# One fixed tile for each expert, its weights loaded before the routing is known

**Profiler page.** One profiled execution on the slowest core, in us unless ns is written; L12 is line 12 of the kernel. 1 busy time (PEld: TensorE's weight loads), 2 busy tenths in 40 slices (PEclk: granted clock), 3 DMA queues, 4 the chain that ended last, 5 costly groups with the idle time before them and its releaser, 6 DMA issues.

```text
span 669.6 us, 8447 instructions
## 1 busy us (share of the span) xinstructions
PE 565.9 (85%) x2746; PEld 451.9 (67%) x2746; DVE 377.2 (56%) x807; ACT 206.6 (31%) x409; POOL 86.5 (13%) x99
## 2 busy tenths in 40 slices
PE   5886398989989256788886869999999999999996
PEld 4744297989989133345442748888888888888885
DVE  4969201010111378787673647676766776777675
ACT  4742032222222115554544421222222222222221
POOL 5000441222230571211100100000000000000000
PEclk9998599999999657997889879999999999999999
DMA  9313627575660120000020043433333333333431
GB/s 306 137 64 149 244 56 249 171 237 199 218 213 12 37 58 10 9 8 9 10 78 0 1 110 103 115 113 110 110 110 110 110 110 110 110 110 110 113 106 64
DMA packets 28038, 71.87 MB, mean 107 GB/s; under 512 B 5100, under 2 KB 16556, under 8 KB 26994
## 3 DMA queue, kind: packets, MB, share of 16 engines
q1 hardware_dynamic: 22386, 64.01, 30.0%
q0 software_dynamic: 2496, 4.67, 3.0%
q10 hardware_dynamic: 3136, 2.95, 1.3%
HBM read 62.88 MB, written 7.48 MB: 105 GB/s over the span
## 4 chain that ended last, share of the span: by engine, by line
PE 69%; DVE 18%; DMA 4%; issue 4%; ACT 4%; SPq 0%; DVEq 0%; POOL 0%; ACTq 0%; POOLq 0%
PE bank L944 26%; PE bank L955 13%; PE bank L740 9%; PE bank L751 9%; DVE mxs L1493 3%; PE bank L830 2%; DVE qs L1484 2%; PE bank L802 2%; PE bank L813 1%; DMA xs<-rows_x,rowi 1%; ACT qs L1125 1%; DMA X<-in_x 1%; DVE qs L1509 1%; DVE X L1467 1%; PE bank L849 1%
## 5 line engine op out<-in xcount | busy, mean ns | idle before, releaser
L944 PE MATMUL bank<-xts,pws 128*128 128x512 f32 x792 | 190.4, 389 | 2.9 <-DVE sg L1629 2.9
L944 PEld LDWEIGHTS bank<-xts,pws 128*128 128x128 f32 x792 | 148.5, 188 | 34.4 <-DVE sg L1629 3.7
L955 PE MATMUL bank<-its,pws 128*128 128x512 f32 x396 | 100.5, 389 | 0.6 <-DVE its L1638 0.6
L955 PEld LDWEIGHTS bank<-its,pws 128*128 128x128 f32 x396 | 74.3, 188 | 16.4 <-DVE its L1638 1.0
L740 PE MATMUL bank<-xsT,ew 128*128 128x192 f32 x352 | 74.3, 337 | 8.0 <-DVE xsT L1441 8.0
L1096 ACT ACTIVATE hh<-bank,ew 128x192 f32<-128x192 f32 x88 | 37.0, 421 | 117.5 <-PE bank L740 117.5
L751 PE MATMUL bank<-hh,ew 128*128 128x192 f32 x352 | 72.4, 330 | 0.0
L1588 DVE TENSOR_TENSOR pws<-pw,pws 128x768 fp32r<-128x768 f32 x33 | 31.6, 958 | 65.6 <-ACT pws L1179 65.5
L1179 ACT ACTIVATE pws<-pw 128x768 fp32r<-128x768 f32 x33 | 27.9, 846 | 129.8 <-DMA pw<-in_pairs 129.8
L740 PEld LDWEIGHTS bank<-xsT,ew 128*128 128x128 f32 x352 | 61.1, 196 | 9.5 <-issue 5.0
L1204 ACT ACTIVATE sg<-bank 128x512 f32<-128x512 f32 x66 | 38.9, 591 | 75.5 <-PE bank L944 75.5
(11 more groups left out here) (229 smaller groups left out, 561.6 us busy)
## 6 DMA issues: line engine op xcount, KB each, us to landing
ew<-in_experts SPq DMA_DIRECT2D x8, 2822.5 KB, 10.9
wb<-rwT_d SPq DMA_DIRECT2D x66, 256.0 KB, 4.2
pw<-in_pairs SPq DMA_DIRECT2D x33, 384.0 KB, 3.3
slot_y<-yg SPq DMA_DIRECT2D x1, 3456.0 KB, 13.5
slot_y<-ys ACTq DMA_DIRECT2D x16, 96.0 KB, 5.4
xs<-rows SPq DMA_DIRECT2D x12, 96.0 KB, 11.3
rows_x<-XN SPq DMA_DIRECT2D x2, 512.0 KB, 3.1
qs<-qs SPq DMA_DIRECT2D x8, 128.0 KB, 2.3
```

Source lines behind the costliest of these rows:

```text
L944: mm = pe.matmul(bank[4 + 2 * n + h][:, :], pws[a][:, w, at:at + P], xts[x][:, k, h * HALF:(h + 1) * HALF], start=(k == 0 and (a, x) == PA ...
L955: mm = pe.matmul(bank[2 * n + h][:, :], pws[a][:, w, at:at + P], its[x][h][:], start=False, stop=stop and (a, x) == PASSES[-1], skip_group ...
```

**Timings so far.**

- time, median of 3 runs: 672.72 us
- profiled execution: 671.42 us, span 669.6 us
- busy: PE / weight loads / DVE / ACT / POOL: 85% / 67% / 56% / 31% / 13%
- DMA in 0 to 17 us: 307 GB/s, engines 94% busy
- 17 to 37.8 us (first attention): 106 GB/s, 30%
- 50.9 to 68.2 us (routing): 169 GB/s, 43%; granted clock 0.82
- 68.2 to 77.4 us: 374 GB/s, 97%; PE not busy, clock 0.50
- 77.4 to 218.8 us (four expert steps): 35.8, 34.6, 36.1, 34.9 us; clock 0.93, 1.00, 0.95, 1.00
- first expert weights: two loads of 2822.5 KB, issued from 59.87 us
- zeros to slot_y: 3456 KB, issued at 10.66 us, 13.5 us to landing

**Computes.**

```python
x = x + L0_xattn(layernorm(x), ctx, ctx, WQ, WK, WV)        # causal, per sample
xn = layernorm(layernorm(x)) * ln_g + ln_b
probs = softmax(xn @ gate_W + gate_b)                       # 8 experts
tw = sigmoid(relu(xn @ tpW1 + tpb1) @ tpW2 + tpb2)
eff_k = clip(round(tw.sum(-1)), 1, 2)                       # 1 or 2 experts for a token
topp, topi = top_k(probs, 2)                                # masked by eff_k, normalised
for e in range(8):                                          # hidden width 1408
    out += w[:, e] * (gelu(xn @ Wi[e] + bi[e]) @ Wo[e] + bo[e])
x = x + out
x = x + L1_xattn(...)                                       # 32 heads, 8 key groups
x = x + L1_ffn(...)                                         # 64 experts, top 8, and a shared one
```

**Modification.**

- Tile t (t < 8) always belongs to expert t. Rows beyond an expert's 192 go to extra tiles from tile 8 on. So at least four pairs of tiles run. Slots come from the count by a comparison and a jump; the expert numbers and the count of tiles are worked out after rowi.
- The weights of experts 0 and 1 are loaded by SyncE right after the other constant weights. For this ew is moved by 384 elements, clear of the first attention's tiles.
- SyncE waits for all of x before it issues the second part of the constants and all that stands behind it. The zeros to slot_y and the store of rows_x stand behind the two weight loads.
- Ranks come from three operations on the logits (a difference, a comparison with a threshold that settles ties, a sum) instead of five on the probabilities. Some operations for the weights of the sum stand later: the normalising behind the marks, the rest behind the expert numbers.
- GpSimd waits for the sixth mark (rowi) where it waited for the seventh; SyncE, ScalarE and TensorE wait for the seventh, now that of the expert numbers, before the first step.

```diff
--- before.py
+++ after.py
@@ -33,14 +33,14 @@
 SC = 2
 CH = SLOTS // SC
 CUT = [(at, CH) for at in range(0, SLOTS, CH)]
-NP = ((T * TOPK + E * (SLOTS - 1)) // SLOTS + 1) // 2
+NP = ((T * TOPK + E - 1 + E * (SLOTS - 1)) // SLOTS + 1) // 2
 NT = 2 * NP
 NH = NT * SC
 GATE = TP + E
 HROWS = 97
 LOGITS = E + TOPK
-MIN_PAIRS = -(-T // (2 * SLOTS))
-CNT = -(-T // SLOTS)
+MIN_PAIRS = E // 2
+CNT = -(-T // SLOTS) - 1
 WO_AT = KC * HID
 BI_AT = WO_AT + HC * D
 BO_AT = BI_AT + HC
...
@@ -104,9 +109,12 @@
     c[:, C_ROW:C_ROW + GPC] = (p[:, None] // HD) % GPC == np.arange(GPC)
     c[:, C_JCOL:C_JCOL + GH] = (p[:, None] // GPC) % GH == np.arange(GH)
     c[:, C_RCOL:C_RCOL + GPC] = p[:, None] % GPC == np.arange(GPC)
-    c[:, C_LOW:C_LOW + E * E] = np.tril(np.ones((E, E)), -1).reshape(-1)
-    c[:, C_FILL:C_FILL + CNT] = SLOTS * np.arange(CNT)
-    c[:, C_TILE:C_TILE + NT] = np.arange(NT)
+    c[:, C_THR:C_THR + E * E] = np.tril(np.full((E, E), -TINY), -1).reshape(-1)
+    c[:, C_FILL:C_FILL + CNT] = SLOTS * (1 + np.arange(CNT))
+    c[:, C_TILE:C_TILE + NT] = np.arange(NT) - E
+    c[:, C_STATIC:C_STATIC + NT] = np.where(np.arange(NT) < E, np.arange(NT), 0)
+    c[:, C_SLOT:C_SLOT + E] = SLOTS * np.arange(E)
+    c[:, C_LESS:C_LESS + E] = -1.0
     c[:, C_CHUNK:C_CHUNK + NH] = np.arange(NH)
     c[:, C_LANE:C_LANE + CH] = np.arange(CH)
     c[:, C_TOKEN:C_TOKEN + B] = np.arange(B) * P
...
@@ -371,6 +380,7 @@
             xsT = [scoped(scope, f"xsT{w}", [P, KC, SLOTS]) for w in range(2)]
             yT = [scoped(scope, f"yT{w}", [P, KC, SLOTS]) for w in range(2)]
             ys = [scoped(scope, f"ys{w}", [P, SC, D]) for w in range(2)]
+            scoped(scope, "apart", [P, 384])
             ew = scoped(scope, "ew", [P, 2, WROW])
         pw = sb("pw", [P, 3, 3 * D])
         with ExitStack() as scope:
...
@@ -403,6 +413,7 @@
             sp.dma_start(wq[:], WQ).then_inc(s_wa, 16)
             sp.dma_start(X[:, 0:2, :], rows_in[:, 0:2]).then_inc(s_x, 16)
             sp.dma_start(X[:, 2:B, :], rows_in[:, 2:B]).then_inc(s_xr, 16)
+            sp.wait_ge(s_xr, 16)
             sp.dma_start(cst[:, C_FIRST:C_END], const[:, C_FIRST:C_END]).then_inc(s_rest, 16)
             for dst, src in (
                 (gbcol[:], ln_cols),
...
@@ -423,6 +434,11 @@
             ):
                 sp.dma_start(dst, src).then_inc(s_wb, 16)
 
+            for w in range(2):
+                sp.wait_ge(f_ys[w], F_YS - SC)
+                sp.dma_start(ew[:, w, :], experts[w]).then_inc(f_ld[w], 16)
+                sp.sem_inc(f_ld[w], 16 * SC)
+
             sp.wait_ge(r_ms, 1)
             zeros = yg[1][:, 0:1, :].to_broadcast([P, NT * SLOTS // P, D])
             sp.dma_start(slot_y.rearrange("(n p) d -> p n d", p=P), zeros).then_inc(r_rows, 16)
...
@@ -432,23 +448,18 @@
                 sp.dma_start(rows_x.rearrange("(b p) d -> p b d", p=P)[:, half], XN[:, half, :]).then_inc(r_rows, 16)
 
 
-            sp.wait_ge(r_mark, 4)
-
-            def load_tile(i, w, first=False):
+            sp.wait_ge(r_mark, 7)
+
+            def load_tile(i, w):
                 sp.wait_ge(f_ys[w], F_YS * (i + 1) - SC)
                 e = sp.value_load(eidi[0:1, bass.ds(2 * i + w, 1)], min_val=0, max_val=E - 1)
                 sp.dma_start(ew[:, w, :], experts[bass.ds(e, 1)].rearrange("o p n -> (o p) n")).then_inc(f_ld[w], 16)
-                if first:
-                    sp.sem_inc(f_ld[w], 16 * SC)
-                else:
-                    sp.wait_ge(f_xs, F_XS * (2 * i + w - 1))
-                    for s in range(SC):
-                        sp.dma_start(xs[w][:, s, :], rows[:, bass.ds((2 * i + w) * SC + s, 1), :]
-                                     .rearrange("p o d -> p (o d)")).then_inc(f_ld[w], 16)
+                sp.wait_ge(f_xs, F_XS * (2 * i + w - 1))
+                for s in range(SC):
+                    sp.dma_start(xs[w][:, s, :], rows[:, bass.ds((2 * i + w) * SC + s, 1), :]
+                                 .rearrange("p o d -> p (o d)")).then_inc(f_ld[w], 16)
 
             pairs_used = sp.value_load(used[0:1, 0:1], min_val=MIN_PAIRS, max_val=NP)
-            load_tile(0, 0, True)
-            load_tile(0, 1, True)
             with sp.Fori(1, NP) as i:
                 with sp.If(i < pairs_used):
                     load_tile(i, 0)
...
@@ -530,7 +543,7 @@
             pool.wait_ge(b_set, 3 * SETS + 1)
 
             pool.wait_ge(r_rows, 48)
-            pool.wait_ge(r_mark, 7)
+            pool.wait_ge(r_mark, 6)
             for w in range(2):
                 for s in range(SC):
                     c = w * SC + s
...
@@ -708,7 +722,7 @@
                                    wvT1[:, k, :], start=(k == 0), stop=(k == KC - 1))
             mm.then_inc(k_v, 1)
             for k in range(TOPK):
-                pe.wait_ge(r_mark, 5 + k)
+                pe.wait_ge(r_mark, 4 + k)
                 for b in range(B):
                     mm = pe.matmul(bank[7][0:CH, 0:2 * NH], lane[:, k, b, :],
                                    coded[:, k, b].rearrange("p t n -> p (t n)"),
...
@@ -726,7 +740,6 @@
                     if c == 0:
                         pe.wait_ge(f_ld[w], F_LD * (i + 1))
                         pe.wait_ge(f_ts[1 - w], i + 1 + w)
-                        pe.wait_ge(r_mark, 7)
                         pe.wait_ge(f_xf[w], F_XS)
                         for s, (at, n) in enumerate(CUT):
                             for k in range(KC):
...
@@ -1341,20 +1354,14 @@
             step(dve.tensor_reduce(r1[:], z10[:, :, 0:E], AX_X, ALU.max))
             dve.tensor_tensor(z8[:], z10[:, :, 0:E], over(r1[:].unsqueeze(2), [P, B, E]), ALU.subtract)\
                 .then_inc(r_mark, 1)
+            mine = over(z10[:, :, 0:E].unsqueeze(3), [P, B, E, E])
+            other = over(z10[:, :, 0:E].unsqueeze(2), [P, B, E, E])
+            step(dve.tensor_tensor(cmp8[:], other, mine, ALU.subtract))
+            below = cst[:, C_THR:C_THR + E * E].rearrange("p (e f) -> p e f", f=E)
+            step(dve.tensor_tensor(cmp8[:], cmp8[:], over(below.unsqueeze(1), [P, B, E, E]), ALU.is_gt))
+            step(dve.tensor_reduce(rank8[:], cmp8[:], AX_X, ALU.add))
+
             dve.wait_ge(r_e, 2)
-            step(dve.tensor_reduce(r1[:], p8[:], AX_X, ALU.add))
-            step(dve.reciprocal(r1[:], r1[:]))
-            step(dve.tensor_tensor(p8[:], p8[:], over(r1[:].unsqueeze(2), [P, B, E]), ALU.mult))
-
-            mine = over(p8[:].unsqueeze(3), [P, B, E, E])
-            other = over(p8[:].unsqueeze(2), [P, B, E, E])
-            several([dve.tensor_tensor(cmp8[:], other, mine, ALU.is_gt),
-                     dve.tensor_tensor(eq8[:], other, mine, ALU.is_equal)])
-            low = cst[:, C_LOW:C_LOW + E * E].rearrange("p (e f) -> p e f", f=E)
-            step(dve.tensor_tensor(eq8[:], eq8[:], over(low.unsqueeze(1), [P, B, E, E]), ALU.mult))
-            step(dve.tensor_tensor(cmp8[:], cmp8[:], eq8[:], ALU.add))
-            step(dve.tensor_reduce(rank8[:], cmp8[:], AX_X, ALU.add))
-
             step(dve.tensor_scalar(e2[:], e2[:], 1.0, None, ALU.add))
             step(dve.reciprocal(e2[:], e2[:]))
             step(dve.tensor_tensor(two[:], e2[:, :, 0], e2[:, :, 1], ALU.add))
...
@@ -1366,32 +1373,27 @@
             step(dve.tensor_tensor(m01[:, :, 1:B + 1].rearrange("p e b -> p b e"), mk[:, 0], mk[:, 1], ALU.add))
             dve.engine_nop().then_inc(r_mark, 1)
 
-            several(dve.tensor_tensor(t8[:, k], mk[:, k], p8[:], ALU.mult) for k in range(TOPK))
             step(dve.tensor_scalar(two[:], two[:], -SKIP, SKIP, ALU.mult, ALU.add))
+            step(dve.tensor_reduce(r1[:], p8[:], AX_X, ALU.add))
+            step(dve.reciprocal(r1[:], r1[:]))
+            step(dve.tensor_tensor(p8[:], p8[:], over(r1[:].unsqueeze(2), [P, B, E]), ALU.mult))
 
             dve.wait_ge(r_p, 1)
-            dve.wait_ge(r_ms, 4)
+            dve.wait_ge(r_ms, 7)
             step(dve.tensor_tensor_scan(before[:].rearrange("p e b -> p (e b)"), cst[:, C_RUN:C_RUN + E * (B + 1)],
                                         bank[5][:, 0:E * (B + 1)], 0.0, ALU.mult, ALU.add))
-            step(dve.tensor_tensor(fill[:], over(before[:, :, B:B + 1], [P, E, CNT]),
-                                   over(cst[:, C_FILL:C_FILL + CNT].unsqueeze(1), [P, E, CNT]), ALU.is_gt))
-            step(dve.tensor_reduce(ntE[:], fill[:], AX_X, ALU.add))
-            step(dve.tensor_tensor_scan(cum[:], cst[:, C_ONES:C_ONES + E], ntE[:], 0.0, ALU.mult, ALU.add))
-            firsts = cst[:, C_TILE:C_TILE + NT].rearrange("p (n w) -> p n w", w=2)[:, :, 0]
             dve.wait_ge(r_p, 2)
-            several([dve.tensor_tensor(eid[:], over(cum[:].unsqueeze(1), [P, NT, E]),
-                                       over(cst[:, C_TILE:C_TILE + NT].unsqueeze(2), [P, NT, E]), ALU.is_le),
-                     dve.tensor_tensor(inuse[:], over(cum[:, E - 1:E], [P, NP]), firsts, ALU.is_gt),
-                     dve.tensor_tensor(base[:], cum[:], ntE[:], ALU.subtract)])
```

(64 more changed lines are left out.)

**Estimate beforehand.** Only what comes before the first xsT, at 78.46 us, could give time; the expert steps are TensorE's and stay four. 5.4 + 0.8, about 6.2 us, gave 666.5 us, range 662.5 to 670.

**Effect.** Run time went down by 1.0%.

With 20 executions of each kernel, the change took 670.24 us in the median (664.09 to 677.78) and the kernel before 676.96 us (670.60 to 681.77). The ratio is 0.9897, with a 95% interval of 0.9865 to 0.9929: 1.0% faster, or 7.0 us of 676.96 (4.8 to 9.1 by the interval). The prediction started from the 672.72 us of the first three runs; its 666.5 us is a ratio of 0.9908 to that.

What follows compares the result with a forecast made beforehand.

Steps and rivals of the forecast that it cites:

- The main cause: Before the first expert step: the gather of xs lasts 9.20 us sharing DMA engines with two weight loads; xsT 5.4 us earlier.
- The shorter ranking gives almost nothing: In the routing before the scan: counting matmuls stand behind the key matmuls on TensorE, so at most 0.4 us comes free.
- Slots and row numbers: From the scan to s8: 2.5 us becomes an estimated 1.7 without expert numbers; rowi about 1.25 us earlier, near 64.5.
- DVE is then the last: Between rowi and first xsT: expert numbers, sum weights, keys and L rows end near 72.6; xsT starts near 73.
- The gather: Before the first expert step: alone on the DMA engines after rowi near 64.5, the gather ends near 69.
- x lands 0.8 us sooner: At the start: x lands after 8.09 us among constants and zeros that now wait for it; an estimated 0.8 us less.
- The sum: Whole kernel: 5.4 + 0.8, about 6.2 us gained; TensorE's clock in the expert steps may give or take 2.
- the two outcomes that were given 0.44 and 0.52: Whole kernel's time: faster by over 1%, chance 0.44, or within 1%, chance 0.52.
- The way to the other side that was named: Expert steps: shifted work makes TensorE run at half clock some 14 us more, losing 7 us; slower had chance 0.04.

**Why the prediction was right, and where it was not.**

**The main cause, shown.** The gain that the traces show comes from one thing: the first gather of rows no longer shares the DMA engines with the two loads of expert weights of 2.8 MB each. In the kernel before, the gathers took 7.0 to 9.2 us from issue to landing, the DMA engines were 97% busy from 68.2 to 77.4 us, and TensorE stood still in that stretch. It was the rows it waited for and not the weights themselves: the loads were issued from 59.87 us, and the first had landed 9.3 us later, near 69.2, while the rows landed at 77.41 (size of each load, us from issue to landing):

```profile
ew<-in_experts SPq DMA_DIRECT2D x2, 2822.5 KB, 9.3
```

With the weights loaded beside the first attention the gathers took 2.6 to 3.2 us, and the first expert step got its input 5.72 us sooner after the logits (24.72 us instead of 30.44). With those loads alone moved in the old kernel, the stretch was 24.10 us and the time 0.9900 of before (0.9821 to 0.9978), against 0.9897 for the whole change; with everything but the early loads the stretch was 30.59 us. The old kernel can load early only because, with this routing, experts 0 and 1 own its first two tiles; the fixed tiles make that so for every routing. The Trainium skill, "DMA: Bandwidth & Descriptors", section "Issuing engines are not separate DMA queues", says that transfers issued by different engines run on the same 16 DMA engines and interleave; the trace agrees: a gather issued by GpSimd took 9.20 us beside loads issued by SyncE, and 2.88 us without them.

**The shorter ranking gives almost nothing: right, its bound a little too low.** The prediction allowed it at most 0.4 us, because the matmuls that count the marks stand behind the key matmuls on TensorE. It measured 0.57 us: the scan starts 7.17 us after the logits instead of 7.74, and DVE waits 1.61 us for those matmuls.

**Slots and row numbers: right, a little under-sized.** The prediction had rowi (the row numbers for the gather) 1.25 us earlier; it came 1.38 us earlier. But an earlier rowi was worth little by itself: with the new routing and the loads put back behind it, the gather still ran beside the weights, and the first step's input came 30.59 us after the logits with the wait for x and 29.47 us without, against 30.44 and 30.51 us in two traces of the kernel before. The times were 0.9939 (0.9894 to 0.9985) and 1.0024 (0.9981 to 1.0068) of before.

**DVE is then the last: right.** The prediction let xsT, the first step's input, start 8.5 us after rowi, behind the expert numbers, the weights of the sum, the keys and the L rows; it was 8.57 us from start to start. With the seven operations for the weights of the sum put behind the expert loop, xsT came 1.59 us sooner in the one trace of that kernel. This is where the routing's gain went: the change takes operations out from in front of rowi and puts 3.16 us of such work between rowi and the keys. The old order with only the loads moved was 0.62 us quicker in this stretch.

**The gather: mechanism right, size off, without effect.** The prediction had the gather's end 4.5 us after rowi. In the old kernel with early loads it was 73.38 - 68.03 = 5.35 us: 2.47 us passed until GpSimd started the second of the two gathers that a tile needs, which it issues one behind the other, and that gather took 2.88 us. In the change DVE ends later and hides that.

**x lands 0.8 us sooner: the step that failed.** The prediction took the landing of x, 8.09 us, to be set by the constants and zeros moved beside it. The zeros were not beside it: they were issued at 10.66 us, and x had landed at 2.10 + 8.09 = 10.19. In the two traces of the change it took 9.04 and 8.89 us, and in two other kernels with the same order of loads 6.85 and 6.86; in four traces without the wait it was 7.80 to 8.80. So no gain is shown. In the first trace of the change the DMA engines were busy for only 0.16 of the microsecond from 10 to 11 us, and x was there at 11.14 (start and end, length, busy us by engine, granted clock, DMA share, GB/s):

```profile
8.00:10.00 2.00, 2.00 (x10) 1.78 (x9) 0.90 (x3) 1.14 (x3) 0.65 (x4) 1.00 0.83 294
10.00:11.00 1.00, 1.00 (x6) 0.74 (x4) 0.00 (x0) 0.00 (x0) 0.00 (x0) 1.00 0.16 54
```

So at its end x was not waiting for bandwidth, and clearing other loads out of its way could not help there. The semaphore that x sets on landing is raised in sixteen steps, and the trace has the time of each: here thirteen came by 9.31 us, the last three at 10.22, 10.52 and 11.14. In the second trace of the change the last two came at 10.06 and 10.99, and in the two traces with an early x all sixteen by 8.96. So a few parts of the load were late; why they were stays open.

**The sum.** The prediction's 6.2 us was 5.4 for the stretch and 0.8 for x. The stretch measured 5.7; x showed no gain. The measured total, 7.0 us, has an interval of 4.8 to 9.1, in which 5.7 lies; traces show nothing that would account for the remaining 1.3 us. That 6.2 comes so close to 7.0 is thus in part luck. The clock of TensorE moves single runs by more than the 2 us that the prediction allowed it: in two traces of the change the time from the first xsT to the end was 600.7 and 589.7 us. The predicted 666.5 us was measured from 672.72; the 20 runs put the kernel before at 676.96 and the change at 670.24, a quarter of a microsecond above the end of the range (670.0), while the ratio, 0.9897, is close to the predicted 0.9908. A gain of 1.03% with an interval of 0.7 to 1.35 lies on the line between the two outcomes that were given 0.44 and 0.52, so it decides nothing between them. The way to the other side that was named, 14 us more at half clock in the expert steps, came at most in part: from 78.9 to 220 us the change was granted 0.95 in one trace and 0.98 in the other, two traces of the kernel before 0.98 and 0.97.

**What to carry to other kernels.**

When a small transfer on the critical path takes several times what it takes alone, look for what shares the DMA engines in that stretch, and move that, not the chain of small operations in front of it. To fix which data is needed first, so that it can be loaded before a decision is known, was worth the whole gain of the stretch before the first expert step; the shorter decision was worth little, because another engine's queue (the key matmuls) and then DVE itself ended later. After such a move read again which engine comes last: here DVE work that had been hidden before the gather became the limit, and a better order of it made that stretch 1.6 us shorter still.

**What the runs showed beyond that.**

The landing of x is not steady. With the wait for x, the same order of loads gave 6.85 to 9.04 us in four traces.

TensorE's clock fell in the first attention, in both kernels. Here is TensorE in two traces of the kernel before, first the one of the profile before, then the second (start us, us, engine, line, operation, tiles, idle time before it):

```profile
16.14 0.49 PE L623 MATMUL bank<-L,tv 128*128 128x128 f32 x2 [1.53 <-ACT tv L1023]
...
17.22 0.60 PE L610 MATMUL bank<-cx,gT 128*128 128x256 f32 x2
17.66 0.61 PE L614 MATMUL bank<-wvT,cx 128*128 128x128 f32 x4
```

```profile
16.40 0.49 PE L623 MATMUL bank<-L,tv 128*128 128x128 f32 x2 [2.06 <-ACT tv L1023]
...
17.86 1.06 PE L610 MATMUL bank<-cx,gT 128*128 128x256 f32 x2
18.71 1.06 PE L614 MATMUL bank<-wvT,cx 128*128 128x128 f32 x4
```

In the second the engine had stood for 2.06 us in front of this, the same matmuls took 1.06 us instead of 0.60, and the logits (z) came 39.41 us after x instead of 37.80. In the first trace of the change TensorE had stood for 3.58 us, the granted clock was 0.50 between 18 and 20 us, which is 1.2 GHz, and z came 39.41 us after x as well. All four traces with the wait for x show this (TensorE had stood for 2.19 to 3.72 us, z came 39.23 to 39.41 us after x), and of the four without it two (39.40 and 39.41 us; 37.78 and 37.80 us in the others). So this cost of 1.6 us may have become more frequent by the change; eight traces do not decide it. The Trainium skill, "TensorE: Matmul & The Clock Gate", section "What's actually happening", says that the throttled state is the default and activity releases it; the slow stretches here follow idle ones, which agrees.
